# Four gated attention and expert layers on one core: order of TensorE, ScalarE and VectorE work in the attentions

**Profile.** One profiled execution on the slowest core, in us unless ns is written; L12 is line 12 of the kernel. 1 busy time (PEld: TensorE's weight loads), 2 busy tenths in 40 slices (PEclk: granted clock), 3 DMA queues, 4 the chain that ended last, 5 costly groups with the idle time before them and its releaser, 6 DMA issues. The chain is left out here.

```text
span 3140.1 us, 45938 instructions
## 1 busy us (share of the span) xinstructions
PE 2541.0 (81%) x14275; PEld 1646.7 (52%) x14275; DVE 1668.2 (53%) x4620; ACT 874.0 (28%) x1550; POOL 777.1 (25%) x1188
## 2 busy tenths in 40 slices
PE   0899699999999688769799599999984454558874
PEld 0566466666666366544466466666653332337333
DVE  2666433333333578743566634444347877871655
ACT  0455222222222256412355222222212221110211
POOL 0333488730000366434233200000002111110231
PEclk8899699999999789969899699999995555555875
DMA  6000000000000200012000000000000000003000
GB/s 169 1 1 1 1 1 1 0 2 0 0 0 0 86 2 2 2 39 70 1 1 1 0 1 1 0 0 0 0 0 1 1 1 1 1 12 96 0 0 27
DMA packets 48862, 40.81 MB, mean 13 GB/s; under 512 B 11681, under 2 KB 38059, under 8 KB 48715
## 3 DMA queue, kind: packets, MB, share of 16 engines
q1 hardware_dynamic: 45555, 32.69, 4.1%
q10 hardware_dynamic: 3120, 6.29, 0.6%
q0 software_dynamic: 48, 0.13, 0.0%
HBM read 36.74 MB, written 2.36 MB: 12 GB/s over the span
## 5 line engine op out<-in xcount | busy, mean ns | idle before, releaser
L1239 DVE TENSOR_TENSOR big_b<-big_b,psum 128x512 f32<-128x512 f32 x256 | 176.2, 688 | 427.5 <-PE psum L1194 371.8
L470 POOL TENSOR_TENSOR all_rstd<-all_spread,minus_half 128x4 f32 x64 | 64.4, 1040 | 1125.4 <-DVE all_spread L434 1125.3
L1183 PEld LDWEIGHTS psum<-big_a,big_b 128*128 128x128 f32 x2048 | 268.6, 192 | 121.5 <-issue 121.5
L1239 DVE TENSOR_TENSOR big_a<-big_a,psum 128x512 f32<-128x512 f32 x200 | 137.6, 688 | 310.5 <-PE psum L1194 261.0
L1214 ACT ACTIVATE big_b<-psum 128x512 f32<-128x512 f32 x256 | 153.0, 598 | 513.3 <-PE psum L1192 513.3
L1192 PE MATMUL psum<-xnT,big_a 128*128 (+1 forms) x512 | 263.2, 596 | 9.0 <-PEq L1046 9.0
L1183 PE MATMUL psum<-big_a,big_b 128*128 128x128 f32 x2048 | 269.5, 275 | 0.0
L1194 PE MATMUL psum<-xnT,big_a 128*128 (+1 forms) x512 | 262.3, 594 | 0.0
L1183 PEld LDWEIGHTS psum<-big_b,big_a 128*128 128x128 f32 x1600 | 209.7, 192 | 94.7 <-issue 93.0
L1214 ACT ACTIVATE big_a<-psum 128x512 f32<-128x512 f32 x200 | 119.5, 598 | 398.5 <-PE psum L1192 398.5
L1605 PE MATMUL psum<-big_a 128*120 128x128 f32 x256 | 66.0, 439 | 192.5 <-POOL big_a L1754 192.5
(11 more groups left out here) (334 smaller groups left out, 4643.9 us busy)
## 6 DMA issues: line engine op xcount, KB each, us to landing
big_b<-expert_weights SPq DMA_DIRECT2D x64, 128.0 KB, 3.0
big_a<-kernel_pad SPq DMA_DIRECT2D x8, 1024.0 KB, 9.8
big_a<-in_L_ffn_w_gate_dram ACTq DMA_DIRECT2D x1, 2048.0 KB, 12.2
big_a<-in_L_ffn_w_up_dram ACTq DMA_DIRECT2D x1, 2048.0 KB, 17.7
out_dram<-x SPq DMA_DIRECT2D x8, 256.0 KB, 2.3
big_a<-in_L_ffn_down_w_dram SPq DMA_DIRECT2D x1, 1536.0 KB, 8.0
big_b<-in_ctx_dram SPq DMA_DIRECT2D x1, 1440.0 KB
wq<-in_L_xattn_Wq_dram SPq DMA_DIRECT2D x2, 256.0 KB, 4.7
```

The source lines that it names most:

```text
L470: pool.tensor_tensor(all_rstd[:, bass.ds(g * G, G)], all_spread[:, bass.ds(g * G, G)], minus_half[:], ALU.pow).then_inc(rstd_ok.sem, 1)
L1183: ins = pe.matmul(sum_bank[order.index(e) % SUMS][:, j * P:(j + 1) * P], hidden[c % HIDDEN][r, j * P:(j + 1) * P], parts[c][2][r, :], star ...
L1239: dve.tensor_tensor(hidden[c % HIDDEN], acted[c % 2], up_bank[c % 2][:, :], ALU.mult).then_inc(h_ok.sem, 1)
```

**Starting point.**

| what | value |
| --- | --- |
| time, median of 3 runs (lowest to highest) | 3146.52 us (3144.38 to 3147.67) |
| profiled execution, own time / span | 3142.87 / 3140.1 us |
| busy share of the span | PE 81%, DVE 53%, PEld 52%, ACT 28%, POOL 25% |
| attention64, layer 0: GpSimd's product at line 739, first start | 114.8 us |
| attention64, layer 2: the same line, last start | 1743.8 us |
| attention16: GpSimd's subtraction at line 996, first to last start | 1083.2 to 1314.0 us |
| 160 to 240 us (layer 0's attention): PE, DVE, ACT, POOL busy of 80 | 80.00, 53.72, 42.88, 25.26 us |
| 1160 to 1240 us (attention16): PE, DVE, ACT, POOL busy of 80 | 68.37, 60.97, 45.77, 51.58 us |

**Task.**

```python
# layers 0 and 2: h = 8 heads, d = 64; scale 64 ** -0.5
q, k, v = x @ Wq, context @ Wk, context @ Wv              # split into heads
attn = softmax(einsum('bhid,bhjd->bhij', q, k) * scale)
out = einsum('bhij,bhjd->bihd', attn, v).reshape(B, Sq, h * d) @ Wo + bo
# layer 1: H = 16 heads, D = 8; scale 8 ** -0.5
q, k, v = query @ Wq + bq, key_value @ Wk + bk, key_value @ Wv + bv
attn = softmax(clip(einsum('bhqd,bhkd->bhqk', q, k) * scale, -10000, 10000))
out = einsum('bhqk,bhkd->bqhd', attn, v).reshape(B, Nq, Cq) @ Wo + bo
# around each: x = x + tanh(g) * out(_layernorm(x))
```

**Modification.** In `attention64` TensorE mixes directly behind scores and makes the query unit after that, and ScalarE copies the mixed outputs ahead of the queries. In `attention16` the projection moves from the next period to the end of the same one, the values' unit goes ahead of the transposes, the key or query unit ahead of the third transpose, both halves of the exponentials stand at the period's start on ScalarE, and VectorE's residual stands behind its division.

```diff
@@ -635,11 +635,10 @@
                         g, c = divmod(ahead, G)
                         if ahead < B:
                             scores(ahead)
-                        if g + 1 < NG:
-                            unit("q", g + 1, c)
                         if 0 <= behind:
                             mix(behind)
                         if g + 1 < NG:
+                            unit("q", g + 1, c)
                             unit("k", g + 1, c)
                         if 0 <= m < B:
                             turn(m)
@@ -680,10 +679,10 @@
                     for m in range(-1, B + 1):
                         ahead, behind = m + 1, m - 1
                         g, c = divmod(ahead, G)
+                        if 0 <= behind:
+                            outputs(behind)
                         if g + 1 < NG:
                             queries(g + 1, c)
-                        if 0 <= behind:
-                            outputs(behind)
                         if ahead < B:
                             exponentials(ahead)
                         if 0 <= m < B:
@@ -782,14 +781,14 @@
             s_bank, t_bank, oz_bank, unit_bank = psum[:, 0:4, 0:4 * KEYS], banks[4:6], banks[6], banks[7]
 
             units = [("k", 0), ("q", 0)]
-            for m in range(-1, B + 2):
-                ahead, last = m + 1, m - 2
-                if 0 <= last < B:
-                    units.append(("o", last))
+            for m in range(-1, B + 1):
+                ahead, behind = m + 1, m - 1
                 if ahead < B:
                     units.append(("v", ahead))
                     if ahead // G + 1 < NG and ahead % G < 2:
                         units.append(("kq"[ahead % G], ahead // G + 1))
+                if 0 <= behind:
+                    units.append(("o", behind))
             copied = {"q": q_ok, "k": plain_ok, "v": v_ok, "o": x_ok}
 
             def after(eng, signal, count):
@@ -864,31 +863,30 @@
                     pe.matmul(oz_bank[:, 0:P], bv_wide, w["wo"][:, 0, :], start=True, stop=True).then_inc(bias_made.sem, 1)
                     keys(0)
                     queries(0)
-                    for m in range(-1, B + 2):
-                        ahead, behind, last = m + 1, m - 1, m - 2
+                    for m in range(-1, B + 1):
+                        ahead, behind = m + 1, m - 1
                         if ahead < B:
                             scores(ahead)
-                        if 0 <= last < B:
-                            project(last)
-                        if 0 <= behind < B:
+                        if 0 <= behind:
                             if behind == 0:
                                 pe.wait_ge(*bias_ok(2))
                                 pe.wait_ge(*blocks_ok(2))
                             mix(behind)
+                        if ahead < B:
+                            values(ahead)
                         if 0 <= m < B:
                             turn(m, 0)
                             turn(m, 1)
-                        if ahead < B:
-                            values(ahead)
-                        if 0 <= m < B:
-                            turn(m, 2)
                         if ahead < B and ahead // G + 1 < NG:
                             if ahead % G == 0:
                                 keys(ahead // G + 1)
                             if ahead % G == 1:
                                 queries(ahead // G + 1)
                         if 0 <= m < B:
+                            turn(m, 2)
                             turn(m, 3)
+                        if 0 <= behind:
+                            project(behind)
 
                 @block.scalar
                 def _(act):
@@ -922,21 +920,20 @@
                     for m in range(-1, B):
                         ahead = m + 1
                         if 0 <= m:
+                            exponentials(m, 0)
                             exponentials(m, 1)
-                            turned_probs(m, 0)
-                            turned_probs(m, 1)
                         if ahead < B:
                             values(ahead)
                         if 0 <= m:
+                            turned_probs(m, 0)
+                            turned_probs(m, 1)
+                        if ahead < B and ahead // G + 1 < NG:
+                            if ahead % G == 0:
+                                keys(ahead // G + 1)
+                            if ahead % G == 1:
+                                queries(ahead // G + 1)
+                        if 0 <= m:
                             turned_probs(m, 2)
-                        if ahead < B:
-                            exponentials(ahead, 0)
-                            if ahead // G + 1 < NG:
-                                if ahead % G == 0:
-                                    keys(ahead // G + 1)
-                                if ahead % G == 1:
-                                    queries(ahead // G + 1)
-                        if 0 <= m:
                             turned_probs(m, 3)
 
                 @block.vector
@@ -971,16 +968,14 @@
                     ins.then_inc(padded.sem, 1)
                     dve.wait_ge(*bias_made(1))
                     dve.tensor_tensor(w["bo"][:], w["bo"][:], oz_bank[:, 0:P], ALU.add).then_inc(bias_ok.sem, 1)
-                    for m in range(-1, B + 2):
-                        ahead, behind, last = m + 1, m - 1, m - 2
+                    for m in range(-1, B + 1):
+                        ahead, behind = m + 1, m - 1
                         if ahead < B:
                             clip(ahead, 0)
-                        if 0 <= last < B:
-                            residual(last)
-                        if ahead < B:
                             clip(ahead, 1)
-                        if 0 <= behind < B:
+                        if 0 <= behind:
                             outputs(behind)
+                            residual(behind)
                     chain_s.close(chain.n)
 
                 @block.gpsimd
```

**Predicted.** It took TensorE's gapless work to bound the 64-wide attentions (zero change) and a loop through VectorE plus the mask wait the 16-head one: 7 us over eight groups and 4 us for the clock, giving 3158 us, range 3147 to 3172.

**Effect.** About level: a run takes 0.32% more time than it did.

The changed kernel takes 3159.04 us (median of 11 runs, 3150.27 to 3162.50) against 3146.55 us of 11 runs of the kernel before (3141.67 to 3153.26). The ratio is 1.0032 with a 95% interval of 1.0019 to 1.0044: slower by about 10 to 12 us. The forecast was 3158 us.

What follows compares the result with a forecast made beforehand.

Steps and rivals of the forecast that it cites:

- the length of the loop: 16-head attention: the projection in its own period closes a loop through VectorE's division, 7.4 us in each of three periods.
- The last period of a group: 16-head attention: the fourth period still waits for GpSimd's last key mask and takes 9.05 us.
- the first period of a group: 16-head attention: counted as one of the three periods of 7.4 us in a group of 31.3 us.
- the price of the clock: 16-head attention: if drops go on, slowed scores and projections lie in the loop; 4 us added, up to 15 more.
- splitting the long gap: 16-head attention: TensorE's gap ahead of a group's first scores, 3.13 us, becomes shorter ones, which may hold the full clock.
- no gain in the 64-wide attentions: Layers 0 and 2: TensorE is busy without a gap and no matmul changes, so zero, give or take 2 us.
- the way in which it might end not slower: Clock drops end, mixing behind scores saves 0.2 us in 48 periods: 3144 us; chances: within 0.2% 0.22, faster 0.10.

**Why the total was right, and two of its steps were not.**

**The main cause of the loss is shown.** In the 16-head attention the projection at the end of its own period chains the next period's scores to VectorE's clips, maxima and division. The full change makes that attention 18.1 us longer (264.1 against 246.0 us). With only the projection put back it took 245.0 us, and the whole kernel 3137.15 us in place of 3159.04 us; TensorE's wait for VectorE's product fell from 31.5 to 2.6 us. Moving the projection alone in the kernel before made it slower by 0.73% (3172.14 us). The loop is not the whole loss: with GpSimd's last key mask of each group made early and the projection left at its new place, the stage took 249.7 us and the kernel 3141.99 us. The kernel before had the wait for that mask without the loop, at 246.0 us. So most of the loss needs both, the loop and the wait for that mask with the fall of the clock behind it. TensorE works its list in order, so a unit that waits holds back whatever stands behind it. The Trainium skill says this in "TensorE: Matmul & The Clock Gate", section "Step-by-step: what each phase is for": matmuls keep the order of the program, and only weight loads are pulled ahead. The trace agrees: after the change the scores start only 0.39 us behind the start of the projection, on which they don't depend, and ahead of that projection TensorE sat idle for 1.10 us.

**Right: the length of the loop.** The forecast took 7.4 us for a period, from rows of the kernel before (1.14 us to the first clip, 5.48 to the product, then product, hand-over and projection). It measured 7.48. The last period of a group, which ends with GpSimd's key mask, was forecast with 9.05 us and measured 9.08.

**Wrong: the first period of a group, and with it the price of the clock.** The forecast used 7.4 us for this period too, and compared a group free of clock drops (31.3 us) with a measured one that held such a drop (30.4 us); 4 us over the whole stage, or 0.5 a group, were added for the clock. The first period measured 8.36 us, since the clock falls to 1.2 GHz under the group's first scores, and these take 1.98 us in place of 1.09 inside the loop. One whole group then reads 8.36 + 7.48 + 7.48 + 9.08 = 32.40 us against 8.41 + 6.80 + 5.73 + 9.44 = 30.38 us before. The two middle periods lose 2.43 us, the others win back 0.41. The stage lost 18.1 us (246.0 to 264.1), and the forecast said 11. That splitting the long gap would hold the clock up didn't happen while the mask wait stayed. With the mask made early, which removes that wait, the clock stayed full for twelve periods in a row.

**Wrong: no gain in the 64-wide attentions.** The forecast held that TensorE, being busy without a gap, would take the same time in any order. It measured 6.60 us per period in place of 6.80, which is 10.2 us over the 52 periods that have queries, keys and mixing, and the kernel with this part alone took 3138.42 us (0.9975 of before, 0.9960 to 0.9989). "Busy for 80.00 of 80.00 us" said that TensorE never waited for another engine, and not that its work had one fixed length. The forecast named these 0.2 us only as a condition of the way in which it might end not slower, with 48 periods where the trace has 52, and put them at nothing in the sum.

**Where the 0.2 us come from.** The order itself is what changed, and the time goes, nearly, with the number of changes of shape. Scores use 64 of the rows of the array and mixing 64 of its columns, everything else all or nearly all of it (96 to 128 rows, 120 to 128 columns). Before, a period had four changes of shape: into scores, scores to queries, queries to mixing, mixing to keys. After, it has three. Taking the unit of 1,024 columns between full-array neighbours as measured (0.86 us for the values) and scaling it by columns, with the pairs that run side by side counted once, the seven units of a period (five of 1,024 columns, two of 960) would take an estimated 5.91 us; 6.80 - 5.91 over four changes is 0.22 us each, and 6.60 - 5.91 over three is 0.23. With queries and keys together and mixing behind them there are four changes again, and the period was 6.75 us, or 0.21 each. The rival, that the two wide units gain by being neighbours, would have made that last kernel 6.60 us per period, and fell, but for 0.05 us that stay unexplained. The weight loads fit: ahead of the keys' matmuls, the first weight load starts 0.42 us early where queries stand before them (1607.96 for 1608.38), and not early where mixing does (1603.00 for both). The Trainium skill states in "TensorEngine Tiling (Array Packing)", section "Tiling Modes", that changing the tiling mode drains the engine. The three periods agree with that, but the traces don't separate such a drain from weight loads that start late.

**The sum.** Two errors of opposite sign, 7 us too little loss in one attention and 10 us of unseen gain in the others, left the total right: forecast 3158, measured 3159.04. So close a hit is luck. By the stages the change costs 18.1 - 10.2 = 7.9 us, which would give 3154.5 us, and by the ratio 6 to 14 us. The medians differ by 12.5 us, and the rest is within what runs of either kernel differ among themselves (3141.67 to 3153.26 us for the kernel before).

**What to carry to other kernels.**

In a software pipeline, ask of each unit that moves what it waits for at its new place and what stands behind it in the same in-order stream: a result may be ready "in the same period" and still be worth using one period later, because the wait for it closes a loop through the slowest chain. Where an engine reads fully busy, its order still has a price: put matmuls of part-array shapes next to each other, and count the changes of shape per period (an estimated 0.2 us each here). When a forecast group is set against a measured one, put the clock drops on both sides or on neither.

**What the runs showed that was not expected.**

- A change of shape on TensorE costs 0.21 to 0.23 us at 2.4 GHz (by the estimate above), and it hides in a busy share of 100%: in the stretch from 1640 to 1720 us, TensorE is busy for 80.00 of 80.00 us before and after.
- The same loop with the same gaps of 1.10 to 1.45 us kept the full clock from 1090 to 1180 us and lost it once in four periods after that. A drop cost about 0.85 us of a period (8.33 against 7.48) when it met the scores of the loop.
- An early key or query unit showed a gain only where the projection stands in the loop. With the old order of the other units the projection then waited 0.68 us for the copy of the keys out of the shared bank, and that period took 9.12 us in place of 8.36. With the projection at its old place the same moves showed no gain beyond the spread between executions.
